# Attention and experts as one unrolled program, with a shorter step pipeline and 64-row maximum scores

## The edit

The hardware loops are gone: each engine's program is unrolled over 36 slots, where before there were 38. In slot s the program projects step s, scores maxima of step s-1, exponentiates s-2, attends s-3 and transposes s-4. The scores for the maxima come straight from the q and k high halves (64 partitions a head, the two heads on partitions 0 to 63 and 64 to 127, each to its own bank), not from the stacked copies; the low half of q is left out of them; the causal mask is added by matmuls, and VectorE takes the maxima of both heads in one plain reduction. The prologue loads the first pair's weights apart from the rest, clears the stack on ScalarE, and takes the inverse root by a power on GpSimd. The later weights are split in 16 chunks, one a slot. The experts run batch by batch.

```diff
-    VAL, MAX, ROW, EXP, ATT, STORE = 2, 2, 3, 4, 5, 6
+        SLOTS = STEPS + 4
+        SHORT = 8
+        RESID = SHORT + len(CHUNKS) + 2
-        SN = [[(0, 3, 0)], [(0, 2, 0), (0, 0, 384)], [(1, 3, 0)], [(1, 2, 0), (1, 0, 384)], [(0, 1, 0), (1, 1, 256)]]
+        SN = [[(3, 0)], [(2, 0), (0, 384)], [(1, 0)]]
+        SN_CUM = [1, 3, 4]
 # SyncE, a slot: the maxima of step s-1, then the copies of step s
+            for s in range(SLOTS):
+                if live(s - 1):
+                    shift(s - 1)
+                if live(s):
+                    dup(s)
 # GpSimd, prologue
-            for kind in (KLO, QSH):
-                g.memset(arena[DH:P, stack_at:stack_at + 8 * 2 * S].rearrange(...)[:, :, kind, :],
-                         0.0).then_inc(ident_done, 1)
+                g.tensor_tensor(rstd[:, tiles], rstd[:, tiles], minus_half, ALU.pow).then_inc(done, 1)
 # ScalarE, a slot
+                if live(n):
+                    expo(n, 4)
+                if live(s):
+                    q_high(s)
+                ...
+                    k_high(s)
+                if live(n):
+                    high(n, 4)
+                if live(m):
+                    expo(m, 0)
+                    high(m, 0)
+                    expo(m, 1)
+                    high(m, 1)
+                    v_high(m)
+                    expo(m, 2)
+                if live(w):
+                    max_row(w)
+                if live(t):
+                    at_high(t)
+                if live(m):
+                    expo(m, 3)
+                    high(m, 2)
+                if SHORT <= s < SHORT + len(CHUNKS):
+                    later_high(s - SHORT)
 # VectorE: maxima, and a slot
-                    v.tensor_tensor_reduce(junk[:, idx % 2, first:first + n], sn_b[idx % 2][:, first:first + n],
-                                           mask[:, S - n:S], -1.0 / SC, 3e38, ALU.add, ALU.min,
-                                           mneg[:, r, QT * h + i:QT * h + i + 1]).then_inc(max_done, 1)
+                for i, first in SN[g]:
+                    v.tensor_reduce(cols_of[:, :, i], heads[:, :, first:first + P * (i + 1)], AX_X, ALU.max,
+                                    negate=True).then_inc(max_done, 1)
+                norm(t, 1); maxima(w, 0); q_low(s); high(n, 3); maxima(w, 1); k_low(s); maxima(w, 2)
+                v_low(m); norm(n, 0); at_low(t); later_low(s - SHORT - 1)      # each if live
 # TensorE: the maximum scores
-                for h, i, first in SN[g]:
-                    st = stack[:, r, :, h]
-                    mm = pe.matmul(sn_b[idx % 2][:, first:first + P * (i + 1)], st[:, QHL, P * i:P * i + P],
-                                   st[:, KHI, 0:P * (i + 1)], start=True, stop=True)
+                if g == 0:
+                    pe.wait_ge(qh_done, w + 1)
+                    pe.wait_ge(kh_done, w + 1)
+                    wait(pe, mrow_done, w)
+                else:
+                    pe.wait_ge(max_done, SN_CUM[-1] * w + SN_CUM[g - 1])
+                for i, first in SN[g]:
+                    for h in range(2):
+                        own = slice(DH * h, DH * h + DH)
+                        pe.matmul(nb[h][:, first:first + P * (i + 1)], halves[own, p, 2, P * i:P * i + P],
+                                  halves[own, p, 1, 0:P * (i + 1)], start=True, stop=False)
+                    for half in range(2):
+                        for h in range(2):
+                            own = slice(DH * h, DH * h + DH)
+                            a = first + P * i + DH * half
+                            mm = pe.matmul(nb[h][:, a:a + DH], half_q[own, half, :], half_k[own, :],
+                                           start=False, stop=(half == 1))
+                mm.then_inc(sn_mm, 1)
 # TensorE: a slot (w = s - 1, m = s - 2, n = s - 3, t = s - 4; each if live)
+                scores_n(w, 0); project(s, 0); project(s, 1); scores_t(m, 0)
+                scores_n(w, 1); scores_t(m, 1); attend(n, 0); values(m); scores_t(m, 2); scores_n(w, 2)
+                scores_t(m, 3); max_transposed(w); transposed(t); attend(n, 1); scores_t(m, 4)
 # TensorE: after the slots
+            up(0)
+            project_out(3, 0)
+            project_out(3, 1)
+            router(0)
+            up(1)
+            project_out(3, 2)
+            project_out(3, 3)
+            for j in range(2, UNITS + DOWN):
+                if j < UNITS:
+                    up(j)                       # b, e = j // E, j % E
+                if j == 6:
+                    x2_transposed(2)
+                if j == 9:
+                    x2_transposed(3)
+                if j == 10:
+                    for b in range(1, B):
+                        router(b)
+                if j >= DOWN:
+                    down(j - DOWN)
 # VectorE: after the slots
+            for j in range(UNITS + DOWN):
+                if j < UNITS:
+                    hidden(j)
+                if j == 1:
+                    gates(0, lambda: residual(3))
+                if j == 7:
+                    x2_low(2)
+                if j == 9:
+                    x2_low(3)
+                if j == 10:
+                    gates(1, lambda: accumulate(j - DOWN))
+                elif j >= DOWN:
+                    accumulate(j - DOWN)
```

More of the change, by code:

```diff
@@ L63, in cut, with names, sizes @@
             return a
+        def names(shape):
+            ax = "abcdef"[:len(shape)]
+            return [f"p ({' '.join(ax)}) -> p {' '.join(ax)}"]
+        def sizes(shape):
+            return {"abcdef"[i]: k for i, k in enumerate(shape) if i}
         def f32(a, *shape):
@@ L93, in build @@
         routl = f16(cut(E // 2), E)
+        order = f32(cut(E), E)
+        minus_half = f32(cut(QT), QT)
         stats = f32(cut(TILES * 6), TILES, 6)
@@ L154, in build @@
[L154 to L164, removed]
+        hh = f16(stack_at, 4, S)
+        hl = f16(stack_at + 4 * S // 2, 4, S)
@@ L167, in build @@
+        nb = [nn[:, 0:S], nn[:, S:2 * S]]
+        heads = nn[:, :].rearrange("p (h n) -> p h n", h=2)
+        XT = [ob[0], ob[1], ob[0], ob[1]]
+        OUT = [nb[0], nb[1], nb[0], nb[1]]
+        X2T = [sb[0][:, :], sb[1][:, :], nb[0], nb[1]]
+        ROUT = [ob[1][:, :], nb[0]]
         x_in = [sem(f"x_in{b}") for b in range(B)]
-        w_in = [sem(f"w_in{i}") for i in range(3)]
+        w0_in = [sem(f"w0_in{i}") for i in range(3)]
+        wr_in = [sem(f"wr_in{i}") for i in range(3)]
         small_in = sem("small_in")
-        ident_done, const_done = sem("ident_done"), sem("const_done")
@@ L220, in minus @@
[L220 to L250, removed]
@@ L275, in ph_wait @@
             else:
[L276 to L294, removed]
+                eng.wait_ge(phd_done, n + 1)
@@ L396, in _ @@
+            g.memset(mask_t, 0.0).then_inc(ident_done, 1)
+            g.memset(half_q, 0.0).then_inc(ident_done, 1)
+            pool.wait_ge(ident_done, 6)
             g.tensor_copy(identb, identf).then_inc(const_done, 1)
-            g.affine_select(out=mask_t, in_=mask[:, 0:P], compare_op=ALU.is_ge, fill=NEG, base=0,
+            g.tensor_tensor(half_k, identf[:, 0:DH], identf[:, DH:P], ALU.add).then_inc(const_done, 1)
+            g.affine_select(out=mask_t, in_=mask_t, compare_op=ALU.is_ge, fill=NEG, base=0,
@@ L444, in _ @@
-            pipeline_moe(pool, moe, 0)
+            for h in range(2):
+                for half in range(2):
+                    rows = slice(DH * h, DH * h + DH)
+                    pool.wait_ge(const_done, 3 + 2 * h + half)
+                    g.affine_select(out=half_q[rows, half, :], in_=half_q[rows, half, :], compare_op=ALU.is_ge,
+                                    fill=NEG, base=-DH * half, pattern=[[1, P]],
+                                    channel_multiplier=-1).then_inc(const_done, 1)
@@ new lines, in power, with normalise @@
+            def power(b, ready, done):
+                tiles = slice(QT * b, QT * b + QT)
+                pool.wait_ge(ready, 9 * (b + 1))
+                g.tensor_tensor(rstd[:, tiles], rstd[:, tiles], minus_half, ALU.pow).then_inc(done, 1)
+            def normalise(b, src, dst, pow_sem, done):
+                pool.wait_ge(pow_sem, b + 1)
+                for t in range(QT * b, QT * b + QT):
+                    g.tensor_scalar(dst[:, t, :], src[:, t, :], mv[:, t, 0:1], rstd[:, t:t + 1],
+                                    ALU.subtract, ALU.mult).then_inc(done, 1)
@@ new lines, in _ @@
+            pool.wait_ge(const_done, 7)
+            power(0, stat_done, pow_done)
+            g.memset(Vh[:, :, :, :, DH:VW], 1.0).then_inc(zero_done, 1)
+            pool.wait_ge(zero_done, 3)
+            g.memset(stack[DH:DH + 1, :, KLO, :, :], SC).then_inc(zero_done, 1)
+            pool.wait_ge(zero_done, 4)
+            for b in range(1, B):
+                power(b, stat_done, pow_done)
+            def low(n, u):
+                if u == 0:
+                    wait(pool, av_mm, 2 * (n - 1))
+                high_wait(pool, n, u)
```

(304 more changed lines are left out.)

860 lines of the change are left out of this document (249 added, 611 removed).

## What the kernel has to compute

```python
# x: (4, 512, 128); 16 heads of 64; 8 experts, up_proj (8, 128, 256), down_proj (8, 128, 128)
def attention(x):                                   # on layernorm(x)
    q, k, v = (einsum('bpm,hmd->bphd', x, W) + bias for each of Q, K, V)
    logits = einsum('bqhd,bkhd->bhqk', q, k) / sqrt(64)
    logits = where(causal, -100000.0, logits)
    attn = einsum('bhqk,bkhd->bqhd', softmax(logits), v)
    return einsum('bqhd,hdm->bqm', attn, O_w) + O_b
def experts(x):                                     # on layernorm(x)
    probs = softmax(x @ router_w.T)
    gate = top 2 of probs, divided by their sum, scattered to (N, 8)
    h = einsum('nh,ehd->end', x, up_proj)
    hidden = silu(h[..., :128]) * h[..., 128:]
    return einsum('ne,enh->nh', gate, einsum('end,edh->enh', hidden, down_proj))
x = x + attention(layernorm(x));  x = x + experts(layernorm(x))
```

## Where the time went without the edit

| | before |
|---|---|
| time, median of 3 runs | 398.83 us (398.1 to 398.98) |
| time of the profiled execution | 399.38 us |
| its span | 397.6 us |
| TensorE matmul busy | 362.7 us (91%), 4721 matmuls |
| VectorE busy | 355.2 us (89%) |
| ScalarE busy | 296.6 us (75%) |
| GpSimd busy | 232.1 us (58%) |
| mean granted clock of TensorE | 0.981 |

### Its profile

How to read it: one execution, slowest core, us unless ns; L and a number is a source line. 1 busy time by engine, 2 the same in 40 slices (tenths; PEclk the granted TensorE clock), 3 DMA queues, 4 the chain that set the end, 5 groups by cost and what they waited for, 6 DMA issues and landing times.

```text
span 397.6 us, 14383 instructions
## 1 busy us (share of the span) xinstructions
PE 362.7 (91%) x4721; PEld 265.4 (67%) x4721; DVE 355.2 (89%) x1305; ACT 296.6 (75%) x566; POOL 232.1 (58%) x204
## 2 busy tenths in 40 slices
PE   0676899999999999999999999999899987899993
PEld 0232477777787777767777777777699944566662
DVE  5877799999999999999999999999996789999995
ACT  1666889889898899889988989899875353555551
POOL 8105467776777666776767667775660014456562
PEclk9968999999999999999999999999999998999999
DMA  8498554345433554345433553346000000000003
GB/s 198 80 227 203 133 109 90 85 98 117 105 79 80 116 113 88 79 96 118 103 79 81 115 119 82 81 104 163 11 4 2 3 0 2 0 0 0 0 0 107
DMA packets 42476, 32.51 MB, mean 82 GB/s; under 512 B 10032, under 2 KB 41936, under 8 KB 42448
## 3 DMA queue, kind: packets, MB, share of 16 engines
q1 hardware_dynamic: 42448, 32.14, 36.6%
HBM read 5.85 MB, written 1.05 MB: 17 GB/s over the span
## 4 chain that ended last, share of the span: by engine, by line
PE 72%; DVE 15%; issue 7%; ACT 3%; DMA 1%; SPq 1%; DVEq 1%; ACTq 0%
PE bank L968 10%; PE bank L969 10%; PE bank L970 10%; PE bank L1057 7%; PE bank L1071 7%; PE bank L1058 7%; PE bank L1085 4%; PE bank L1087 4%; PE bank L1086 4%; PE bank L1125 3%; DVE arena L770 3%; PE bank L1059 3%; DVE arena L946 2%; DVE arena L786 1%; DVE arena L778 1%
## 5 line engine op out<-in xcount | busy, mean ns | idle before, releaser
L424 POOL TENSOR_TENSOR arena<-arena 128x512 f16<-128x512 f32 x152 | 179.8, 1192 | 79.5 <-ACT arena L531 69.0
L968 PE MATMUL bank<-arena 128*128 (+3 forms) x528 | 119.8, 261 | 10.3 <-DVE arena L936 5.1
L969 PE MATMUL bank<-arena 128*128 (+3 forms) x528 | 121.2, 262 | 0.0
L770 DVE CUSTOM_DVE_ANT_0 arena<-bank,arena 128x128 bf16<-128x128 f32 (+3 forms) x256 | 117.4, 487 | 3.0 <-issue 2.4
L970 PE MATMUL bank<-arena 128*128 (+3 forms) x528 | 119.4, 261 | 0.0
L524 ACT ACTIVATE arena<-bank 128x512 f32<-128x512 f32 x160 | 95.3, 596 | 19.8 <-PE bank L1059 18.7
L531 ACT ACTIVATE arena<-arena 128x512 f16<-128x512 f32 x128 | 81.3, 635 | 0.0
L1057 PE MATMUL bank<-arena 128*128 128x128 f16 (+3 forms) x256 | 76.7, 299 | 0.7 <-ACT arena L524 0.6
L1058 PE MATMUL bank<-arena 128*128 128x128 f16 (+3 forms) x256 | 73.3, 299 | 0.0
L968 PEld LDWEIGHTS bank<-arena 128*128 128x128 f16 (+1 forms) x528 | 52.0, 99 | 30.3 <-DVE arena L786 6.1
L441 POOL TENSOR_TENSOR arena<-arena 128x512 f16<-128x512 f32 x32 | 37.0, 1158 | 55.0 <-ACT arena L624 50.2
(11 more groups left out here) (95 smaller groups left out, 578.8 us busy)
## 6 DMA issues: line engine op xcount, KB each, us to landing
arena<-arena SPq DMA_DIRECT2D x64, 192.0 KB, 2.8
arena<-arena SPq DMA_DIRECT2D x64, 128.0 KB, 2.4
arena<-arena SPq DMA_DIRECT2D x64, 64.0 KB, 2.4
arena<-in_L_attn_x_dram SPq DMA_DIRECT2D x4, 256.0 KB, 3.8
arena<-in_L_ffn_up_proj_dram SPq DMA_DIRECT2D x2, 512.0 KB, 4.6
out_dram<-arena SPq DMA_DIRECT2D x4, 256.0 KB, 2.8
arena<-in_L_attn_Q_w_dram SPq DMA_DIRECT2D x1, 512.0 KB, 5.3
arena<-in_L_attn_K_w_dram SPq DMA_DIRECT2D x1, 512.0 KB, 4.3
```

Source lines behind the costliest of these rows:

```text
L424: g.tensor_tensor(Pl[:, n[1] % 2, u, :], P32[:, (5 * n[1] + u) % 4, :], Ph[:, n[1] % 2, u, :], ALU.subtract).then_inc(pl_done, 1)
L770: v.tensor_tensor_reduce(junk[:, idx % 2, first:first + n], sn_b[idx % 2][:, first:first + n], mask[:, S - n:S], -1.0 / SC, 3e38, ALU.add, ...
L968: pe.matmul(dst, ah, bh, start=first, stop=False)
L969: pe.matmul(dst, ah, bl, start=False, stop=False)
```

## Measured

Slower: a run takes 3.2% more time than it did.

The changed kernel takes 411.5 us (median of 4 runs, 410.67 to 412.51) where the kernel before takes 398.49: a ratio of 1.0321, 95% interval 1.03 to 1.0343. It is slower by 13 us. One run further down, of 410.4 us, was in a slower state than the others of its kernel and stands in no ratio.

What follows compares the result with a forecast made beforehand. The prediction took TensorE to set the loop's pace, busy 8.04 of 8.1 us a step. From 398.8 us it took 5, 7, 2 and 2 and added 3, giving 386 us, between 374 and 398.

Steps and rivals of the forecast that it cites:

- The 64-row scores: Maximum scores in the loop: two heads at once on 64-row tiles, less new mask matmuls, save 0.15 us a step, 5 us.
- The charge of 0.1 us a step: Between neighbouring steps: row maxima cross ScalarE and a DMA of 2.4 us or more; costs 0.1 us a step, 3 us.
- The rival that was named for slower: Loop steps: the two heads' tiles run one after the other, 1.07 + 0.5 us a step, near 436 us; slower overall 0.11.
- The lesser form: Milder slower case in the loop: a wait of 0.6 us a step for the maxima's chain, time near 402 us.
- The fill, two steps shorter: Fill before the steady loop: only TensorE idle time comes back; two steps fewer are worth 7 us.
- the lower bound of 20 and the 6.6 steps: Fill: some 20 to 28 us of TensorE idle time, taken as spread over 6.6 steps.
- The first normalisation: Prologue: it ran beside GpSimd's long fills, which move to ScalarE; estimated gain 2 us.
- The way into the experts: Between attention and experts: TensorE idle 5.9 of 31.5 us; batch order may close 2 us.
- The sum of the forecast: Whole kernel: 398.8 - 5 - 7 - 2 - 2 + 3 = 386 us; chance of faster 0.86.
- 5 won and 3 charged: Loop, 32 steps: 5 us saved on the maximum scores, 3 us charged for the maxima's way through ScalarE and a DMA.

Runs made afterwards that it cites:

- One run further down, of 410.4 us: Slowest run of the changed kernel with the transpose of the maxima put behind the attention result's transposes; that kernel's time 404.08 us, ratio 1.0108.

## Looking back

### Why the prediction was wrong

The main cause of the 13 us is the change of row tile on TensorE. The maximum scores run as three groups of 64-row matmuls in each step, between matmuls on 128 rows, and each of the six changes costs 0.1 us of TensorE's stream, 0.58 us a step. A new wait of 0.36 us a step for VectorE's last reduction comes on top, and 0.32 us of columns are saved; together that is the 0.62 us by which the steady step grew, from 8.13 us in the mean to 8.74. Over the steady steps, 23 of the 31 from the first to the last transposed result, it makes 14.2 us. One added 64-row matmul of 64 columns a step made 418.6 us; the same matmul on 128 rows made 413.4, so the change of tile costs by itself. With one 128-row matmul of the same columns in place of each 64-row pair the kernel fell from 403.3 to 385.8 us, 17.5 us in 32 steps, both with the two waits described below moved out of the way.

Point by point:

- *The 64-row scores were to save 0.15 us a step.* This is the step that failed. The forecast had no term for going from 128 rows to 64 and back, 0.58 us a step. Its columns were priced well: it had 0.29 us if the mask matmuls of the two heads run in pairs and 0.04 if not, and took a value between; they do run in pairs, as the scores do (two matmuls of 512 columns in 0.22 us), and 0.32 us of columns went.
- The Trainium skill, page "TensorEngine Tiling (Array Packing)", section "Key Properties", says that changing the tiling mode drains TensorE. The trace agrees and gives the size here, 0.1 us at each change.
- *The charge of 0.1 us a step for the maxima's way through ScalarE and a DMA was the wrong wait.* In the steady steps no wait names the DMA. The transpose of the maxima waited 0.36 us a step for the last reduction on VectorE, ahead of that way.
- *The rival that was named for slower was the wrong one.* It had the two heads run one after the other, 436 us; the overlap was there and the loss lay around it. Its sum was wrong, too: the kernel before already spends the 1.07 us a step on these columns, so one after the other would add the masks' 0.5 us alone, 16 us to the 398.8, and with the other terms end near 407. The lesser form, a wait of 0.6 us a step for the maxima's chain at 402 us, was right in that this chain waits, and wrong in the size and the place of the wait.
- *The waits for VectorE are a second cause, and each cause partly hides the other.* With the transposes of the maxima moved later alone the kernel took 404.1 us; with the 64-row tiles alone replaced 403.5 us, not the 394 that six changes at 0.1 us would give, because TensorE then waited longer for two reductions, 0.46 and 0.3 us a step. Moving both waits alone gave 403.3. Only both together brought 385.8. So of 25.7 us, 8.2 came with the moves alone and 17.5 with the row tiles after them; with the row tiles first, these bring 8 and the moves after them 17.7. The times therefore do not rank the two; that the changes are the larger is read from TensorE's stream, 0.58 against 0.36 us a step. Either of them left in place keeps the kernel 1% slower than before.
- *The fill, two steps shorter, was to bring 7 us.* It brought 6.7 (46.9 to 40.1 us from the first projection to the first transposed result). The number is right, but it is no clean gain: 12 projection matmuls of 512 columns and 24 value matmuls of 128 fewer stand in the fill, and 30 attention matmuls of 64 or 65 columns more, some 3 us of work at 0.215, 0.056 and 0.03 us each that has to be done later. Later weights were moved out of the fill as well (145 GB/s of DMA there before, 80 after), and the two were not parted. Of its working, 28 us of idle time follow from the trace before, the lower bound of 20 and the 6.6 steps do not.
- *The first normalisation was to come 2 us sooner.* It came later: the first projection starts at 14.81 us, not 12.05. VectorE's first statistics start 0.67 us later, as the input lands later. The inverse root by a power on GpSimd took 1.04 us where root and reciprocal took 0.20 and 0.18. ScalarE took the two large fills, and a weight half that VectorE needs ahead of the normalisation waited behind them until 6.8 us; GpSimd kept a fill of 1 partition and 4,096 elements, 3.50 us, beside which VectorE's first normalisation took 4.02 us (3.22 before, beside fills as well); the second batch's, beside no fill, took 1.1. This is read from the traces and was not tried on its own.
- *The way into the experts was to bring 2 us.* From the last transposed result to the end it was 7.0 us shorter, though the order of the output projection changed as well, and the two were not parted.
- The sum of the forecast, 386 us, is what the kernel does without the changes of row tile and with the waits moved, 385.8 us. That this agrees is in part luck: there, too, the start is 2.7 us late where 2 were to be won, the end wins 7 where 2 were forecast, and the steps from the first to the last transposed result win 1 (247.8 to 246.7 us) where 2 were forecast, 5 won and 3 charged.

Left open: the last eight steps of the attention, which lost 9.9 us (60.9 to 70.8). With the changes of row tile and the waits gone they still take 67.8 us, so 6.9 us have another cause. Some of it is the work that the fill no longer does, some are single stops of TensorE, the largest 2.4 us while the bias of the output is loaded in 8.1 us; neither was tried. And the runs without 64-row tiles do not compute the second head's maxima from its own scores; they show the price of the changes and are not a finished kernel.

### What to carry to other kernels

Count the changes between row tiles in an inner step, and price each by a stretch in which nothing waits, before counting the columns saved. By the numbers here a group of 64-row matmuls among matmuls on 128 rows has to save more than 0.2 us, two changes, to pay; the three groups of a step saved 0.32 us together and paid 0.58. Read an engine that is 98% busy by start-to-start distances, since gaps shorter than an instruction do not show in its busy time. Where two costs stand in one in-order stream, taking one away can move the other into its place, so remove both, and one after the other, before judging either.

### What was not expected of the hardware

A change between matmuls on 128 rows and on 64 rows takes 0.1 us in either direction, at full granted clock and with no wait left open: 0.44 against 0.24 us from one 128-row matmul, over a single 64-column matmul, to the next. The weight load behind a change starts only with its own matmul, where elsewhere it starts 0.06 us ahead of one (205.39 against 205.45 us). The time goes with it: 418.6 against 413.4 us for one such detour a step.
